# A two-layer gated block in one launch: order of the first norm, fewer clock-keeping matmuls, and the order around unit 5's transposes

**Profiler page.** One profiled execution on the slowest core, in us unless ns is written; L12 is line 12 of the kernel. 1 busy time (PEld: TensorE's weight loads), 2 busy tenths in 40 slices (PEclk: granted clock), 3 DMA queues, 4 the chain that ended last, 5 costly groups with the idle time before them and its releaser, 6 DMA issues. The chain is left out here.

```text
span 163.3 us, 2227 instructions
## 1 busy us (share of the span) xinstructions
PE 129.8 (79%) x769; PEld 85.4 (52%) x769; DVE 111.1 (68%) x256; ACT 90.4 (55%) x165; POOL 34.7 (21%) x70
## 2 busy tenths in 40 slices
PE   6748999969998999908948999999637876990970
PEld 6537984324333657605525666766435744860760
DVE  5957997779999899545882566124546699926930
ACT  3542698044857868893447777584762316327121
POOL 7712000049000000000764002300361032300600
PEclk9955799987999999995799999999987999999598
DMA  4899800000000000000000000000000000000033
GB/s 139 273 362 366 253 9 2 0 0 0 0 0 4 2 0 0 0 0 4 0 0 0 2 0 4 2 0 0 4 0 0 0 0 0 4 0 2 0 128 130
DMA packets 7094, 6.90 MB, mean 42 GB/s; under 512 B 1320, under 2 KB 6826, under 8 KB 7082
## 3 DMA queue, kind: packets, MB, share of 16 engines
q1 hardware_dynamic: 7072, 6.75, 12.7%
q10 hardware_dynamic: 10, 0.00, 0.0%
HBM read 5.70 MB, written 1.05 MB: 41 GB/s over the span
## 5 line engine op out<-in xcount | busy, mean ns | idle before, releaser
L832 PE MATMUL ps<-wT,xhi 128*128 128x512 bf16 x64 | 25.3, 395 | 0.7 <-ACT xlo L542 0.7
L833 PE MATMUL ps<-wT,xlo 128*128 128x512 bf16 x64 | 25.3, 395 | 0.0
L1215 DVE SCALAR_TENSOR_TENSOR hbuf<-ps,pscale,sil 128x512 f32<-128x512 f32 x16 | 11.9, 747 | 15.7 <-PE ps L833 7.8
L406 POOL TENSOR_SCALAR ve<-mv 128x2 f32<-128x2 f32 (+2 forms) x11 | 2.4, 215 | 72.2 <-DVE mv L1097 72.0
L891 PE MATMUL ps<-wT,wgu_raw 128*128 128x256 bf16 x128 | 17.5, 282 | 0.0
L1091 DVE BATCH_NORM_STATS2 stats<-xs 128x6 f32<-128x256 f32 x32 | 12.4, 413 | 3.1 <-DMA xs<-in_x_dram 2.7
L570 ACT ACTIVATE sil<-ps 128x512 f32<-128x512 f32 x16 | 9.6, 598 | 8.3 <-PE ps L833 8.2
L583 ACT ACTIVATE wgu_raw<-ps 128x512 f16<-128x512 f32 x16 | 9.6, 597 | 8.1 <-PE ps L871 8.1
L891 PEld LDWEIGHTS ps<-wT,wgu_raw 128*128 128x128 f16 x128 | 13.0, 101 | 1.6
L1103 DVE TENSOR_SCALAR xn<-xs,mv,rstd 128x256 f32<-128x256 f32 x26 | 11.7, 498 | 1.3 <-POOL rstd L395 0.9
L531 ACT ACTIVATE wscale<-ps 128x1024 bf16<-128x1024 f32 x6 | 6.1, 1025 | 9.3 <-PE ps L754 9.3
(11 more groups left out here) (165 smaller groups left out, 277.4 us busy)
## 6 DMA issues: line engine op xcount, KB each, us to landing
wgu_raw<-in_L_ffn_w_gate_up_dram SPq DMA_DIRECT2D x4, 512.0 KB, 8.8
ctx_sb<-in_ctx_dram SPq DMA_DIRECT2D x2, 512.0 KB, 8.3
wp_raw<-in_L_ffn_w_proj_dram SPq DMA_DIRECT2D x1, 1024.0 KB, 10.4
out_dram<-xs SPq DMA_DIRECT2D x4, 256.0 KB, 2.2
xs<-in_x_dram SPq DMA_DIRECT2D x2, 256.0 KB, 2.9
xs<-in_x_dram SPq DMA_DIRECT2D x1, 512.0 KB, 7.6
wlin_raw<-in_L_ffn_weight_dram SPq DMA_DIRECT2D x1, 256.0 KB, 9.2
bias_bc<-in_L_ffn_bias_dram SPq DMA_DIRECT2D x1, 128.0 KB, 8.8
```

Of the source, the lines that this page charges most:

```text
L832: pe.matmul(ps[:, bank, :], xhi[:, h, c, o:o + P], w, start=(c == 0), stop=False)
L833: mm = pe.matmul(ps[:, bank, :], xlo[:, h, c, o:o + P], w, start=False, stop=(c == CH - 1))
L1215: dve.scalar_tensor_tensor(out=hbuf[:, b, :], in0=ps[:, 1 + b, :], scalar=pscale[:, 0:1], in1=sil[:, b, :], op0=ALU.mult, op1=ALU.mult).th ...
```

**Timings so far.**

| | before |
|---|---|
| median of 3 | 163.47 us (163.19 to 165.22) |
| profiled execution, its own time | 165.08 us |
| its span | 163.3 us |
| mean granted TensorE clock | 0.912 |
| TensorE busy | 129.8 us (79%), 769 matmuls |
| VectorE busy | 111.1 us (68%) |
| ScalarE busy | 90.4 us (55%) |
| GpSimd busy | 34.7 us (21%) |

**Reference program.**

```python
x = x + tanh(g_xattn[0]) * wkv(w, u, k=layernorm(x), v=ctx)              # decayed scan over 64 steps
x = x + tanh(g_ffn[0]) * ffn0(layernorm(x))
x = x + tanh(g_xattn[1]) * attention(layernorm(x), ctx, mask)
x = x + tanh(g_ffn[1]) * fp8_linear(layernorm(x), weight, weight_scale, bias)

def ffn0(x):                             # x 16x64x256, w_gate_up 2048x256, w_proj 256x1024
    wq_gu = ternary_quant(w_gate_up)     # one scale per 64 weights: mean of |w|
    gate, up = split(x @ wq_gu.T)
    h = silu(gate) * up
    return rms_norm(h) @ ternary_quant(w_proj).T
```

**Patch.** In front, VectorE norms half 0 before it computes half 1's statistics, and norms half 1 after the first scan; the keys of half 1 are transposed after the third and fourth weight pair, not before. Of the 28 wide `keep_warm` matmuls ahead of unit 0 (10, 10 and 8) the first group is left, with 6. Around unit 5, ScalarE takes `h_high(5)` ahead of `silu(6)`, and TensorE issues `y_back(1)` ahead of `h_left(5)`. VectorE norms tiles 4 and 5 ahead of the statistics of 6 and 7, and the reduction `valid` goes to unit 8. The buffer that the square writes is doubled. GpSimd computes `mean_square(0)` before the split of the last weights.

```diff
-WARM_FFN = 8
-    WARM_FRONT = 10
+    WARM_FRONT = 6
-        sq = spare[:, 2 * CT:3 * CT]
+        sq = spare[:, 2 * CT:4 * CT].rearrange('p (b t) -> p b t', b=2)
...
             power(1, 6, 2, 3)
+            mean_square(0)
             for n in range(4):
                 if n > 0:
                     pool.wait_ge(wl_ready, n)
                 weight_part(n)
-            mean_square(0)
...
             front_values(1)
-            front_keys(1)
             weights_in(2)
             weights_in(3)
             invert(0)
+            front_keys(1)
             weights_in(4)
...
-                act.activation(sq[:, :], hbuf[:, n % 2, :], ACT.Square, accum_out=ssq[:, f, i:i + 1]).then_inc(sq_ready, 1)
+                act.activation(sq[:, n % 2, :], hbuf[:, n % 2, :], ACT.Square, accum_out=ssq[:, f, i:i + 1]).then_inc(sq_ready, 1)
...
             for n in range(UNITS):
+                if n == 6:
+                    h_high(n - 1)
                 silu(n)
                 if n >= 1:
                     square(n - 1)
-                    h_high(n - 1)
+                    if n != 6:
+                        h_high(n - 1)
                     h_low(n - 1)
...
             front_values(1)
+            weight_transposes(2)
+            weight_transposes(3)
             front_keys(1)
-            for p in range(2, PAIRS):
-                weight_transposes(p)
+            weight_transposes(4)
+            weight_transposes(5)
...
             spread_scales()
-            keep_warm(WARM_FRONT, 0, wabs)
             ffn_in(0)
...
             weight_rest(2)
-            pe.wait_ge(G_ready, CHUNKS * CH)
-            keep_warm(WARM_FFN, 0, wabs)
...
                     project(n - 2)
+                if n == 6:
+                    y_back(1)
                 if 1 <= n <= UNITS:
                     h_left(n - 1)
...
-                if n == 6:
-                    y_back(1)
...
+            ln_apply(0, 0, TPC, 1)
             dve.wait_ge(in_x[2], 16)
             ln_stats(0, TPC, TPC)
-            ln_apply(0, 0, TPC, 1)
+            wkv(0)
             ln_apply(0, TPC, TPC, 2)
-            wkv(0)
             weights_abs(0)
...
                     mix_pair(3)
+                    ln_apply(1, 4, 2, 2)
                     ln_stats(1, 6, 2)
                 if n == 7:
-                    ln_apply(1, 4, 2, 2)
                     ln_apply(1, 6, 2, 3)
+                if n == 8:
                     dve.wait_ge(const_ready, 2)
                     dve.tensor_reduce(valid[:, :], mask_f[:, :, :], AX_X, ALU.max)
-                if n == 8:
```

**Forecast.** It took VectorE as the limit up to unit 4 and TensorE as setting the time after the middle. Sum: 163.5 - 2.0 (front) - 3.5 (middle) + 0.8 (unread matmuls) = 158.8 us, range 155.8 to 161.8.

**Effect.** Faster: a run takes 4.4% less time than it did.

| | before | after |
|---|---|---|
| median | 163.83 us (163.19 to 165.22, 4 executions) | 157.01 us (155.65 to 157.22, 4 executions) |
| span of the profiled execution | 163.3 us | 155.3 us |
| mean granted TensorE clock | 0.912 | 0.922 |
| TensorE busy | 129.8 us | 123.1 us |
| VectorE busy | 111.1 us | 108.7 us |

The ratio is 0.9555, with a 95% interval from 0.9471 to 0.964, so the kernel is faster by 3.6 to 5.3%. On two other chips, later, the ratio was 0.9642 (0.9503 to 0.9782) and 0.9645 (0.9561 to 0.9728). Medians in this text are over all executions, while ratios and their intervals leave out those in which the chip was in a slower state.

What follows compares the result with a forecast made beforehand.

Steps and rivals of the forecast that it cites:

- The front was to give 2.0 us: Start of the kernel: norming half 0 first lets its key transposes start earlier; net gain of 2.0 us.
- the earlier start: In front: half 0's key transposes can follow the context transposes, 2.9 us earlier.
- The charge for half 1's norm: In front: half 1's norm, 1.38 us, now stands behind the first scans in VectorE's chain.
- The unread matmuls were to cost 0.8 us by their absence: Ahead of unit 0: removal gives back little, clock returns only under units 0 and 1; charged 0.8 us.
- The strongest way to no gain: Units 0 to 3: TensorE stays at 1.2 GHz, 3 us more lost, about 162.0 us; within 2% 0.21.
- The middle was to give 3.5 us: Around the table block: earlier y_back(1) and gate(7), norm of tiles 4 and 5 not waiting; gain 3.5 us.
- gate(7) started about where it was predicted: Unit 7: gate(7) can start at about 73.7 us, where it started at 76.27 us.
- That it would run at full clock: Unit 7: gate(7) would run at full clock once y_back(1) needs only y; no separate size.
- From gate(8) on: Behind the middle: TensorE sets the time, so most of the middle's 3.5 us stays.

**Why the prediction was right, and where its sizes were off.**

The prediction said 158.8 us with a range of 155.8 to 161.8, and faster by over 2% with a chance of 0.75. The kernel went from 163.83 to 157.01 us. It is faster for two reasons of about equal size: in front, VectorE's chain up to the weight scales ends at 25.92 and not 30.00 us, and around the swap of ScalarE's tables gate(8), the first product of unit 8, starts 13.4 and not 17.7 us after the first table load. Alone on the kernel before, the front's order measured 161.37 against 164.82 us and the middle's 159.48 against 164.82 us.

**The front was to give 2.0 us and gave 4.1.** This is the term that was mis-sized, and in two places. The prediction saw that TensorE worked at a low clock behind its wait of 2.88 us, but counted only the earlier start, as if the clock stayed as it was. It did not: with the wait cut to 0.84 us the granted clock from 8 to 19 us was 1.00 in place of 0.53 (0.69 and 0.84 in two other traces with the old order). How much that is was measured apart: with the old order and 22 unread transposes laid into the wait, the stretch from half 1's statistics to the scales took 17.52 in place of 20.17 us. So 2.7 of the 3.7 us gained in that stretch can be had without any reordering. The earlier start that was counted is worth little by itself: with the clock up in both, the stretch took 17.52 us with the late norm and 17.27 us with the early norm alone, and the latter had four unread matmuls fewer. So the term had the right sign partly by luck. The charge for half 1's norm, 1.38 us behind the first scan, was no charge: with that norm put back ahead of the scan and only half 0's norm early, the scales came 0.55 us later, since VectorE then waits 1.49 us for GpSimd's rstd.

The second place is the first group of unread matmuls, which the prediction left out of the sum. With the new order and ten of them the weight sums started 0.57 and 0.82 us after the last copy that they need, and 0.05 us with six; the stretch took 17.01 and 17.29 us with ten, and 16.5 us with six (mean of seven traces, 15.93 to 16.82). In the kernel before the ten held the sums by at most 0.28 us.

The Trainium skill, page "TensorE: Matmul & The Clock Gate", section "HAM oscillation — how this bites in real kernels", tells of a kernel whose waits for DMA brought TensorE to the half clock again and again. The traces agree in part: in the kernel before the clock fell at 8.2 us, behind a wait of 1.18 us for the context's DMA, and stayed down through the wait of 2.88 us for a normed tile; in two other traces with that order it fell inside the wait for the tile.

**The unread matmuls were to cost 0.8 us by their absence; 0.44 us was lost** between the scales and the table load. One pair of traces doesn't fix such a size. From the scales to `ffn_mul(5)`, VectorE's last product ahead of the swap, four traces with all 28 matmuls took 36.4 to 36.8 us. Without the later two groups eight traces with the early norm took 36.6 to 37.8 us (mean 37.3) and one with the old order 36.4 us. So the loss is 0 to 1.4 us, about 0.7 on average, near the 0.8 that was charged. The mechanism was right as well: VectorE is the limit there, the ten matmuls were not in its way, and the clock came back at 42.5 us, before unit 1. What unit 0 lost at the lower clock appears at unit 2, where VectorE waits up to 1.04 us for TensorE (0.67 us in the changed kernel's first trace, 0.34 us in the kernel before). The strongest way to no gain, a low clock through units 0 to 3, did not happen; it ended with unit 0. It was also priced too low: by its own figures, 6.5 against 3.8 us a unit, four units would cost 10.8 us and not 3 (and 158.8 and 3 make 161.8, not 162.0). With all 28 put back into the changed kernel, the ten ran wholly at the lower clock (4.45 us), unit 0's product came 0.9 us later, and `ffn_mul(5)` came 38.1 us after the scales, later than in any trace without them.

**The middle was to give 3.5 us and gave 4.2.** gate(7) started about where it was predicted, once the gains ahead of it are taken off (69.9 us, and 73.7 less 3.6 is 70.1). That it would run at full clock was wrong: its products took 0.63 us each. It made next to no difference, and this was shown: with the clock held up through unit 7 by ten unread matmuls, the time from table load to gate(8) stayed 13.21 us. Over all traces of the new order it is 13.21 or 13.22 us with unit 7 at full clock, and 13.21 to 13.44 us with it at the lower one. The path there is mostly VectorE's: the scans' result y, its return to tokens on TensorE, the mix into x, statistics, rstd, norm. What counted was that this path starts earlier and that GpSimd is off it: two tiles are normed in 0.73 us, where four took 3.76 us beside the weight split. Undone one at a time, the norm's and GpSimd's order is worth 1.3 us and the early high part and y_back 1.9 us.

**From gate(8) on** nothing changed (78.3 and 78.2 us), as predicted: TensorE, then the tail, set the time.

What the middle is worth depends on the execution of the kernel before, and the 4.2 us are near the upper end. From `ffn_mul(5)` to gate(8) the old order took 18.18 and 18.17 us in two traces, and 15.30 and 15.36 us in two others; the new order took 13.7 to 14.0 us in all seven traces that have it whole. So the middle gives 4.2 to 4.5 us or 1.3 to 1.7 us. The 2.8 us between the two kinds of trace lie in three places. From `ffn_mul(5)` to y_back(1) they differ by 1.1 us (7.7 and 6.6 us), as ScalarE's swap began 0.5 us after `ffn_mul(5)` in the one kind and 0.4 to 0.6 us before it in the other. From y_back(1) to `ffn_mul(7)` they differ by 0.5 to 1.0 us (5.41 and 5.21, 4.74 and 4.42 us); in the shorter ones y_back(1) or most of unit 7's products ran at full clock. From `ffn_mul(7)` to gate(8) they differ by 0.7 to 1.3 us (5.03 and 5.23, 3.94 and 4.32 us); in the shorter ones less of the norm ran beside GpSimd's split. Why ScalarE came earlier in two of the four stays open.

**What to carry to other kernels.**

When a change shortens a wait of TensorE, price the work behind the wait at the clock that it will then have, and test that price by filling the wait with unread transposes while the order stays. Before adding unread matmuls to hold the clock, look who sets the time behind them: in front, filling the wait gave 2.7 us because TensorE's transposes fed VectorE's chain, and at unit 7 it gave nothing. And look at every unread matmul that ends where real work begins: behind the new front the ten ahead of the weight sums held them by 0.57 and 0.82 us. Before the gain of a change is read from one pair of traces, look how far the old kernel's own traces differ over that stretch: here 15.3 and 18.2 us.

**What the runs showed of the hardware.**

A stretch of low clock that is kept away from one place can turn up at the next: with unit 7 held at 1.00, the stretch from 76 to 81 us had 0.70, and without it 0.71 and 1.00. In the changed kernel a low stretch under unit 8 makes `ffn_mul(8)` 1.3 to 1.6 us later (5.21 against 3.89 and 3.66 us after `ffn_mul(7)`) and one under unit 7 costs 0.2 us (13.44 against 13.21 us). The changed kernel's executions spread over 3.5 us (155.31 to 158.84); how much of that is the place of the low stretch was not measured. The Trainium skill, page "TensorE: Matmul & The Clock Gate", section "What's actually happening", says that the point at which the clock changes varies from run to run; the three traces of the changed kernel agree.

In front the record of the granted clock and the durations don't always agree. It has 1.00 from 1 to 8 us in every trace, but the ten small transposes at 5.4 to 6.4 us took 1.31 us in some traces and 2.40 us in others, as at the lower clock.

A norm of one tile on VectorE took 0.37 us alone and 0.94 us, as the mean of four, beside GpSimd's elementwise split of the weights. The more of it the split covers, the longer it takes: the four tiles took 3.76 us where the split began 0.19 us ahead of them, 3.06 us where it began 0.35 us behind their start, and 2.59 us at 0.53 us behind. The Trainium skill, page "GPSIMD Engine Reference", section "1. Specifications", names the SBUF interfaces as shared between the two engines, with contention for VectorE instructions in a two-port mode or with two SBUF inputs. The durations agree that the two get in each other's way; which of these cases the norm is, no run shows.

The landing of the second half of x, which heads the front's chain, varied from 9.04 to 10.68 us between executions, so absolute marks in front compare only after that is taken off.
